# Tables, split weights and the first tile of a local attention layer made in the attention before it

## The diff under test

Three things move. The tables are made in eight parts in the tiles of the last sequence but one, and the split weights in six parts in the last sequence. Tile 0 (and the load of tile 1) goes ahead: it is turned, and split, inside the last tile of the global attention, for which `h_in` gets a place of its own behind the other buffers. What is left of the last norms goes behind the first slots of the local pipeline. The load of the feed-forward weights goes to the start of the kernel (first layer) and to the third tile (second layer), and their split from slot 1 to slot 6.

```diff
-        h_in = part(2, DIM)
+        part(2 * DIM)
...
         q_nrm = part(INNER)
+        h_in = part(2, DIM)
# SyncE
+            load_ff_weights(0)
...
                 shifted(l, 1, 1)
-                sp.wait_ge(S["stream"], 2 * l + 1)
-                load_ff_weights(l)
...
                     values_own(l, t)
+                    if l and t == 2:
+                        sp.wait_ge(S["stream"], 2 * l + 1)
+                        load_ff_weights(l)
# GpSimd
-            for s in (SLOTS - 2, SLOTS - 1):
-                slot_norms(s, s % 2, min(s - 2, TILES))
+            slot_norms(SLOTS - 2, 0, SLOTS - 4)
...
                         k_normed(t)
+                    if l == 0 and t == 0:
+                        slot_norms(SLOTS - 1, 1, SLOTS - 3)
# ScalarE
+            def first_h():
+                act.wait_ge(S["xt_ps"], 1)
+                A(hT_hi[:, 0, :], bank(7, P), ACT.Copy).then_inc(S["h_hi"], 1)
...
                     A(pT[:, 0:n], bank(4, n), ACT.Copy).then_inc(S["a_pt_a"], 1)
+                    if last and i == TPB - 1:
+                        first_h()
...
-            for t in (TILES - 2, TILES - 1):
-                o_apply(t, t % TPB, t + 2)
+            o_apply(TILES - 2, TPB - 2, TILES)
...
                     slot(t)
+                    if l == 0 and t == -2:
+                        o_apply(TILES - 1, TPB - 1, TILES + 1)
# VectorE
+            def table_part(i):
+                V.tensor_tensor(tab[:, i], base[:, i], qks[:], ALU.mult).then_inc(S["tab_part"], 1)
+
+            def weights_part(i):
+                c = slice((i % 3) * INNER, (i % 3 + 1) * INNER)
+                if i < 3:
+                    V.tensor_copy(w_qkv_hi[:, c], w_qkv[:, c]).then_inc(S["w_part"], 1)
+                else:
+                    dve.wait_ge(S["w_part"], i - 2)
+                    V.tensor_tensor(w_qkv_lo[:, c], w_qkv[:, c], w_qkv_hi[:, c].bitcast(f32), ALU.subtract).then_inc(S["w_part"], 1)
+
+            def first_low():
+                dve.wait_ge(S["h_hi"], 1)
+                V.tensor_tensor(hT_lo[:, 0, :], bank(7, P), hT_hi[:, 0, :].bitcast(f32), ALU.subtract).then_inc(S["h_t"], 1)
...
                     slot_aggr(g, i % 2, which, g + 1)
+                    if bt == BATCH - 2:
+                        table_part(i)
+                    if bt == BATCH - 1 and i < 6:
+                        weights_part(i)
...
+            dve.wait_ge(S["a_y"], 2 * TPB)
+            dve.sem_inc(S["h_go"], 1)
...
             first_attention(BATCH - 2, 0, more=False)
             first_attention(BATCH - 1, 1, more=False, last=True)
-
-            attention_weights_high(0)
...
+            first_low()
...
             slot_stats(0, (T - 1, TPB - 1), None, (T - 4, B1, TPB - 4))
...
-            rotation_tables()
...
-            attention_weights_low(0)
...
             slot_aggr(T, 0, (O, Y), T + 1)
...
+            def last_sums():
+                for k in (3, 2):
+                    x1_sum(B1, TPB - k, T - k)
+                dve.wait_ge(S["ln_rs"], T)
+                slot_apply(yt_(B1, TPB - 5), xt_(B1, TPB - 5), 1, Y).then_inc(S["a_y"], 1)
+                V.memset(wkT[:, :, 2 * P - WINDOW:], 0.0).then_inc(S["dve_step"], 1)
+                V.memset(wvs[WINDOW:P, 0, :], 0.0).then_inc(S["dve_step"], 1)
+                dve.wait_ge(S["dve_step"], 2)
+                dve.sem_inc(S["stream"], 1)
+                x1_sum(B1, TPB - 1, T - 1)
+                dve.wait_ge(S["ln_rs"], T + 1)
+                slot_apply(yt_(B1, TPB - 4), xt_(B1, TPB - 4), 0, Y).then_inc(S["a_y"], 1)
+                wait_then_go(S["x1_step"], T, 1)
+                for k, at in ((3, Y), (2, N), (1, O)):
+                    last = V.bn_stats(st3[:, 1, at, :], xt_(B1, TPB - k))
+                last.then_inc(S["ln_step"], 1)
+                slot_aggr(T + 1, 1, (O, N, Y), T + 2)
+
+            def last_norms():
+                dve.wait_ge(S["ln_rs"], T + 2)
+                for k, at in ((3, Y), (2, N), (1, O)):
+                    slot_apply(yt_(B1, TPB - k), xt_(B1, TPB - k), 1, at).then_inc(S["a_y"], 1)
+                dve.wait_ge(S["a_y"], TILES)
...
                     if here(t - 3):
                         residual(t - 3)
-                    if t == 1:
+                    if l == 0 and t == -1:
+                        last_sums()
+                    if l == 0 and t == 0:
+                        last_norms()
+                    if t == 6:
                         ff_weights()
# TensorE
                     pe.wait_ge(S["a_pt_a"], g + 1)
+                    if last and i == TPB - 1:
+                        pe.wait_ge(*h_loaded(0, 0, 0))
+                        tr(bank(7, P), h_in[:, 0, :], ident[:]).then_inc(S["xt_ps"], 1)
...
-                pe.wait_ge(S["wa_lo"], l + 1)
+                pe.wait_ge(*((S["wa_lo"], l + 1) if l else (S["w_part"], 6)))
...
+                    if G == 1:
+                        pe.wait_ge(S["a_o"], TILES)
...
-                    if here(t + 2):
+                    if here(t + 2) and l + t + 2:
                         xt(t + 2)
```

More of the change, by code:

```diff
@@ L174, in build_program @@
         turned = (5, 2)
-        names = """consts iota0 h_go w_in_ld wa_ld wf_ld x_ld zeroed n_step n_mv n_rstd ln_step ln_mv ln_rs x1_step a_xn ch_ps
+        names = """consts iota0 h_go w_in_ld tab_part w_part wa_ld wf_ld x_ld zeroed n_step n_mv n_rstd ln_step ln_mv ln_rs x1_step a_xn ch_ps
             ch_a ch_v a_sc a_nm a_exp a_pt a_pt_a a_pt_v a_pv a_o a_oap a_bcol dve_step pool_step stream h_ld0
@@ L814, in _ @@
                 first_attention(2 * p + 1, 1)
+            dve.wait_ge(S["a_y"], 2 * TPB)
+            dve.sem_inc(S["h_go"], 1)
+            dve.wait_ge(S["consts"], 5 * DMA)
+            dve.wait_ge(S["wa_ld"], DMA * WA_LOADS)
             first_attention(BATCH - 2, 0, more=False)
             first_attention(BATCH - 1, 1, more=False, last=True)
-            attention_weights_high(0)
-            dve.wait_ge(S["a_y"], 2 * TPB)
-            dve.sem_inc(S["h_go"], 1)
+            first_low()
             T, B1 = TILES, BATCH - 1
@@ L823, in _ @@
             slot_stats(0, (T - 1, TPB - 1), None, (T - 4, B1, TPB - 4))
[L825 to L830, removed]
-            slot_aggr(T, 0, (O, Y), T + 1)
-            dve.wait_ge(S["dve_step"], 2)
@@ L833, in _ @@
-            dve.sem_inc(S["stream"], 1)
-            dve.wait_ge(S["consts"], 5 * DMA)
-            rotation_tables()
[L836 to L842, removed]
@@ L843, in _ @@
-            slot_aggr(T + 1, 1, (O, N, Y), T + 2)
-            attention_weights_low(0)
[L845 to L848, removed]
+            slot_aggr(T, 0, (O, Y), T + 1)
+            dve.wait_ge(S["w_part"], 6)
+            dve.wait_ge(S["tab_part"], TPB)
+            dve.sem_inc(S["wa_hi"], 1)
+            dve.sem_inc(S["wa_lo"], 1)
@@ new lines, in _ @@
+            dve.sem_inc(S["tab_ok"], 1)
+            def last_sums():
[15 more added lines that the diff above has]
+                slot_aggr(T + 1, 1, (O, N, Y), T + 2)
@@ L921, in slot @@
                         rotate(t, 0)
-                    if here(t + 1):
+                    if here(t + 1) and l + t + 1:
                         h_low(t + 1)
@@ L1239, in slot @@
                             pe.wait_ge(S["stream"], 2 * l + 1)
+                    if l == 0 and t == 0:
+                        pe.wait_ge(S["stream"], 1)
                     if here(t):
```

## The program it belongs to

```python
x = x + _layernorm(attn_ref(_layernorm(x), W, b))            # global, causal
x = x + _layernorm(ffn_ref(_layernorm(x), ...))              # two layers, each:

def _layer(x, wqkv, qs, ksc, wo, lg, lb, w1, b1, w2, b2):
    h = shift_token(x)                 # second half of the channels from the token before
    q, k, v = jnp.split(h @ wqkv, 3, axis=-1)
    ...                                # 8 heads
    q, k = l2norm(q) * qs, l2norm(k) * ksc
    q, k = rotary_xpos(q, k)
    o = local_attention(q, k, v)
    x = x + o @ wo
    h = _layernorm(shift_token(x)) * lg + lb
    a, g = jnp.split(h @ w1 + b1, 2, axis=-1)
    return x + (a * gelu(g)) @ w2 + b2
```

## Where the time went without the edit

| | before |
|---|---|
| median of 3 runs | 1624.48 us (1622.97 to 1625.3) |
| profiled execution, its time | 1624.95 us |
| its span | 1622.9 us |
| TensorE matmul busy | 1463.7 us (90%) |
| VectorE busy | 1386.8 us (85%) |
| ScalarE busy | 1216.4 us (75%) |
| GpSimd busy | 998.7 us (62%) |
| mean granted TensorE clock | 0.966 |

### One profiled run, no edit

How to read it: one execution, slowest core, us unless ns; L and a number is a source line. 1 busy time by engine, 2 the same in 40 slices (tenths; PEclk the granted TensorE clock), 3 DMA queues, 4 the chain that set the end, 5 groups by cost and what they waited for, 6 DMA issues and landing times.

```text
span 1622.9 us, 44245 instructions
## 1 busy us (share of the span) xinstructions
PE 1463.7 (90%) x15904; PEld 1189.2 (73%) x15904; DVE 1386.8 (85%) x3317; ACT 1216.4 (75%) x3797; POOL 998.7 (62%) x910
## 2 busy tenths in 40 slices
PE   5999994999999999999699889999999999969990
PEld 3777763788888888787588768888888888857880
DVE  4787766999999999999477789999999999956776
ACT  3676662899999999999444379999999999964446
POOL 4343445788888887888111278887888888731117
PEclk9999997999999999999899999999999999989995
DMA  5000001111111221111112111211111211111113
GB/s 161 6 1 1 1 1 26 41 43 43 44 43 43 46 46 43 43 44 38 40 33 69 25 34 44 46 45 43 43 43 43 46 44 44 41 40 33 34 50 104
DMA packets 126935, 67.25 MB, mean 41 GB/s; under 512 B 89940, under 2 KB 109824, under 8 KB 126720
## 3 DMA queue, kind: packets, MB, share of 16 engines
q1 hardware_dynamic: 126720, 64.42, 17.0%
HBM read 10.10 MB, written 4.19 MB: 9 GB/s over the span
## 4 chain that ended last, share of the span: by engine, by line
PE 39%; DVE 35%; issue 16%; ACT 7%; POOL 2%; DMA 0%; ACTq 0%; POOLq 0%; SPq 0%; DVEq 0%
DVE wnegmax L896 10%; DVE ss L870 9%; DVE region L880 9%; PE PS L1049 7%; PE PS L1296 5%; PE PS L1051 5%; PE PS L1050 5%; ACT region L559 5%; PE PS L1114 5%; PE PS L1087 4%; PE PS L1102 2%; PE PS L1070 2%; DVE region L891 2%; DVE hT_lo L862 2%; DVE ys L914 2%
## 5 line engine op out<-in xcount | busy, mean ns | idle before, releaser
L441 POOL TENSOR_TENSOR rr<-ss,half_neg 128x16 f32<-128x16 f32 x128 | 372.6, 2911 | 172.3 <-DVE region L891 172.0
L576 ACT ACTIVATE region<-PS,wnegmax 128x128 f32<-128x128 f32 x1024 | 365.2, 383 | 16.3 <-DVE wnegmax L896 2.7
L419 POOL TENSOR_TENSOR region<-region 128x512 f32<-128x512 f32 x256 | 322.9, 1282 | 28.0 <-DVE region L880 27.9
L880 DVE TENSOR_TENSOR region<-PS,tab 128x1024 f32<-128x1024 f32 x256 | 312.0, 1219 | 29.1 <-ACT region L559 15.3
L576 ACT ACTIVATION_READ_ACCUMULATOR region<-PS,wnegmax 128x1 f32 x1024 | 226.9, 222 | 0.0
L1049 PE MATMUL PS<-w_qkv_hi,hT_hi 128*128 128x512 f32 x384 | 178.6, 465 | 27.4 <-DVE hT_lo L862 15.5
L559 ACT ACTIVATE region<-PS 128x512 f32<-128x512 f32 x256 | 153.9, 601 | 53.2 <-PE PS L1051 53.1
L907 DVE TENSOR_TENSOR region<-region,PS 128x512 f32<-128x512 f32 x256 | 175.7, 686 | 8.8
L896 DVE TENSOR_REDUCE wnegmax<-PS 128x4 f32<-128x512 f32 x256 | 173.6, 679 | 8.8 <-PE PS L1221 8.8
L1181 PE MATMUL PS<-ident,region 128*128 128x128 f32 x1024 | 156.3, 276 | 19.9 <-DVE region L907 18.1
L591 ACT ACTIVATE region<-PS 128x512 f32<-128x512 f32 x256 | 156.3, 610 | 22.1 <-PE PS L1181 22.1
(11 more groups left out here) (126 smaller groups left out, 3365.5 us busy)
## 6 DMA issues: line engine op xcount, KB each, us to landing
region<-region SPq DMA_DIRECT2D x254, 128.0 KB, 2.3
xs<-in_L_attn_x SPq DMA_DIRECT2D x8, 512.0 KB, 3.9
region<-ys SPq DMA_DIRECT2D x128, 32.0 KB, 1.7
region<-ys SPq DMA_DIRECT2D x32, 128.0 KB
out<-region SPq DMA_DIRECT2D x8, 512.0 KB, 3.2
region<-ys SPq DMA_DIRECT2D x128, 28.0 KB, 1.8
region<-ys SPq DMA_DIRECT2D x32, 112.0 KB
w_qkv<-in_L_ffn_wqkv SPq DMA_DIRECT2D x3, 768.0 KB, 4.4
```

The costliest lines, as they stand in the source:

```text
L419: return pool.tensor_tensor(halves(rsum[:, s * INNER:(s + 1) * INNER]), halves(terms[:, s, 0, :]), halves(terms[:, s, 1, :])[:, :, ::-1, : ...
L441: pool.tensor_tensor(rr[:], ss[:, t % 2, :], half_neg[:], ALU.pow).then_inc(S["rr_ok"], 1)
L576: last = A(wprob[:, r, g, :], bank(3 + r, P, g * P), ACT.Exp, bias=wnegmax[:, h:h + 1], accum_out=wrowsum[:, u, 4 * r + g:4 * r + g + 1])
L880: V.tensor_tensor(terms[:, s].rearrange("p a (h d) -> p a h d", d=DH), bank(s).rearrange("p (h d) -> p h d", d=DH).unsqueeze(1).broadcast_ ...
```

## On the chip

The kernel now needs 0.77% less time.

The changed kernel takes 1612.01 us (median of 6 runs, 1610.89 to 1612.66) against 1624.48 us (6 runs): 12.5 us less, ratio 0.9923 with a 95% interval of 0.991 to 0.9935. The prediction named 1617.0 us and a range down to 1612.5. The profiled executions are 1611.42 us (span 1609.4) and 1624.95 us (span 1622.9), 13.5 us apart.

The account below looks back on a forecast made before the run. Bound: the serial hand-over from global attention to first local layer. Second tile's low half 8.8 us earlier, less about 0.9 and some 1, split about even; stated net 7 to 8 us, giving 1617.0 us, range 1612.5 to 1621.0.

Parts of the forecast that it names:

- the hand-over: From global attention to first local layer: 12.9 us between last value product and first projection, predicted to bound the kernel.
- the first projection: First TensorE product of the local layer: predicted about 0.7 us behind the last value product, at some 252, 12 us earlier.
- the moved sums and statistics: Last norms' VectorE work with fills, 3.2 us together: predicted between first tile's sums of squares and its second rotation.
- the second tile's low half: VectorE in the first local layer: predicted 9.3 us after the first projection instead of 6.0, some 8.8 us earlier.
- the last three norms: About 0.9 us, with small GpSimd steps, predicted to fall into the slot after the second tile's low half.
- The added parts: Table and weight pieces in the global attention: predicted to lengthen the last sequence's short first tiles by some 1 us.
- The first tile's hand-over: Start of the first local layer: predicted gain some 8.8 us, taken at the second tile's low half.
- The split of the feed-forward weights: In the local layers: predicted only to change slots, from the fill into slots VectorE fills, about even.
- The strongest way to a slower end: Norm steps in first slots hold up the fill; second layer's third-slot weight loads delay shifted loads: 1629 us.

## Looking back

### Why the predicted gain came out too small

**The main cause is the new order of the hand-over.** Tile 0 is loaded, turned, split and projected at once behind the last value products, and the last norms go behind the first slots (turns of the pipeline). In the profiled executions, counted from the last row maximum of the global attention, the second tile's low half came 10.35 us earlier. With this order, and tables and weights put back between the stages, 6.45 us of that stayed; with tables and weights moved and the old order, 3.25 us. In the old order tile 0's low half stands on VectorE behind norms that wait for GpSimd and ScalarE, and TensorE idled 6.60 us even with its weights ready. No run parts the two halves of the new order, tile 0 ahead and the norms behind.

The measured times agree: 1615.41 us with the new order and tables and weights put back, 9.5 us less than before, and 1621.58 us with only these moved, 3.3 us less; the change gave 12.5. The 9.5 us are not the order's alone, since that kernel also has the moved split of the feed-forward weights and the shorter stretches behind the local attentions, of which more below.

**Right: the way the hand-over is shortened, and its main lines.** The prediction had the first projection some 12 us earlier, at 252; it came at 251.59 instead of 264.20. It had the moved sums and statistics on VectorE ahead of the second tile's low half, which should come 9.3 us behind the first projection and 8.8 us earlier than before; it came 8.9 us behind it and 9.8 us earlier. It priced the last three norms at 0.9 us; between the second and the third tile 0.74 us were lost. It did not see that in the old order the tables and the low weights cost what they did by holding up two small additions on GpSimd, 1.89 and 1.35 us, and that the high weights cost nothing.

**Wrong: the sum of 7 to 8 us.** The prediction's terms, 8.8 us less 0.9 and less 1, make 6.9 at most, a little under the 7 to 8 that it states. The range ended at 1612.5 us and the time was 1612.01. From the last row maximum to the last sum the profiled executions differ by 14.0 us. Four terms were mis-sized, all to the same side; the largest is the last, which stood at nothing:

- The added parts were to lengthen the short first tiles of the last sequence by 1 us. They cost nothing: from the first to the last row maximum the global attention took 217.70 us after 217.73, with 5.0 us more of work on VectorE. VectorE's waits became shorter instead: ahead of the row maxima it waited 31.9 us for TensorE and not 35.2.
- The first tile's hand-over was worth 10.35 us, counted from the last row maximum (9.77 us of shift and the 0.58 us by which that came later), not 8.8.
- The split of the feed-forward weights was called about even. It was not quite: in slot 1 it stood on the path while the pipeline filled, held TensorE up for 2.47 us instead of 0.73, and the clock fell to half again behind that wait. With the split alone put back in the first layer, tile 63 came 0.7 us later. From the third tile to tile 63 the kernel gained 1.2 us in all; what gave the other 0.6 stays open.
- The clock behind the two local attentions was not in the sum. In the profiled executions the stretch from the last tile to the first group's result took 56.4 and 56.6 us instead of 58.1 and 58.1, 3.2 us together. TensorE waits 8 us there in both kernels, and its clock falls to half; in all it was at half for some 10 us of each stretch instead of 17. In the first layer it came back to full some 2 us earlier, and in both it did not fall ahead of the first feed-forward products. With idle matmuls in that wait the kernel before fell from 1624.92 to 1620.11 us, the kernel after took 1610.16, and the difference of the two was 9.95 us instead of 12.5. So some 2.5 us of the measured gain are put down to the clock; the medians' intervals overlap, and the traces, with 3.2 us, show it more surely. Without these 3.2 us the kernel would have taken some 1615 us, an estimate, and that lies inside the range.

This last part is not a lasting merit of the change. With 1.76 us of needless vector work in the middle of each layer, in the new order, the two stretches took 58.3 and 58.1 us again. What sets which of the two lengths an execution gets stays open. All six executions of the changed kernel had a mean granted clock of 0.973 or 0.974, and those of the kernel before 0.965 to 0.969. But with the tables and weights put back, executions of one kernel took 1613.6 and 1614.1 us at 0.973 and 0.974, and 1616.7 and 1617.2 us at 0.971 and 0.970. The Trainium skill's "TensorE: Matmul & The Clock Gate", section "Part 1: The HAM clock gate (the 'warmup' mystery)", says of the start of a kernel that the number of matmuls at half clock varies from run to run of one kernel; the start is not what is at issue here, but the executions just named agree that the clock can differ between runs of one kernel.

The strongest way to a slower end was that norm steps in the first slots, and the weight loads in the third slot of the second layer, would eat the gain. Between the second and the third tile, where the norms went, 0.74 us were lost, and over the second layer's 64 tiles the shift stayed at -12.0 us, so the loads cost nothing.

### What to carry to other kernels

Between two stages look first at the order in which the engine that both need meets its work. Here the next stage's first tile was loaded, turned and split inside the last tile of the old one, with the old stage's last norms put behind it, and that was worth twice as much (6.45 against 3.25 us) as taking 5 us of serial vector work out of the gap. Ask also whom such work holds up: the tables and weights cost those 3.25 us through additions on GpSimd that ran beside them. Work moved into tiles where VectorE waited for TensorE was free here (5.0 us of it, and the stage as long as before); work in the pipeline's first slots held TensorE up for 2.47 us instead of 0.73. And a wait of TensorE had a second price: the products behind the 8 us wait ran at half the clock, and that stretch came out 56.4 or 58.1 us long in kernels of the same order, without a cause that these runs can name.

### What the runs showed of the hardware

An addition on GpSimd of three elements a partition, 0.19 us as a rule, took 2.08 us beside VectorE's tables and 1.55 us beside its low weights, and ended when they did. Beside the high weights, a conversion with one input, it took 0.75 us. The rows of the kernel before:

```profile
254.29 2.08 POOL L400 TENSOR_TENSOR rstd<-mv,eps 128x3 f32<-128x3 f32 x1 [1.86 <-DVE mv L760]
...
259.93 1.55 POOL L400 TENSOR_TENSOR rstd<-mv,eps 128x3 f32<-128x3 f32 x1 [2.21 <-DVE mv L760]
```

The tables ran from 254.06 to 256.32 and the addition ended at 256.37; the low weights ran from 259.71 to 261.43 and the addition ended at 261.48. With both moved away it took 0.19 and 0.20 us, and the hand-over was shorter by 3.25 us, which is what the two additions had lost (3.24): the old order paid for tables and low weights in the norms' chain. The Trainium skill's "SBUF — State Buffer", sections "Who interferes with whom" and "Summary: rules for kernel authors", says that a VectorE instruction with two inputs in SBUF contends with a GpSimd instruction that reads SBUF, and that the later one waits for the whole instruction; this trace agrees, with the additions issued some 0.2 us later and ended 0.05 us later.

TensorE's clock: 28 idle matmuls in a wait of 8 us kept it at full through the wait, and were worth 4.8 us to the kernel before (1624.92 to 1620.11 us). For the kernel after no gain is shown: 1612.01 and 1610.16 us come from different sets of runs, the intervals overlap, and in the profiled executions the idle matmuls saved 0.6 us from the last row maximum to the last group's result. The clock then fell later instead, in three of the four stretches just ahead of the first feed-forward products (at about 787 us in the first layer of the kernel after).
